# A two-member attention block on eight cores: later loads of the feed-forward weights, and small moves in TensorE's order

### What is the reference?

```python
# x (16, 112, 320), context (16, 375, 192); 20 heads of 16; feed-forward width 1280
h1 = _ln(x, n1_g, n1_b)
x = _attn(h1, h1, q1, k1, v1, o1_w, o1_b, heads) + x
h2 = _ln(x, n2_g, n2_b)
x = _attn(h2, context, q2, k2, v2, o2_w, o2_b, heads) + x
h3 = _ln(x, n3_g, n3_b)
proj = h3 @ ff_w1 + ff_b1
a, g = jnp.split(proj, 2, axis=-1)
ff = a * jax.nn.gelu(g, approximate=False) @ ff_w2 + ff_b2
return ff + x
```

### What does the change do?

The first feed-forward weights (`w1`) are asked for only when the maxima of both members' self-attention are ready (`doubled` 2), the second (`w2`) and its bias when the first maxima of cross-attention are (`doubled` 3); the small `b1` rows are asked for ahead of both. Four fillers become one. The third tile of context values of member 0 goes ahead of `heads_return(0, 0)`, with the banks exchanged to suit. `heads_return(1, 0)` goes ahead of the last turn of maxima, `heads_columns(1, 0)` ahead of its split. In two rounds the split comes behind the fourth maximum of its group, not the third.

```diff
-    ("tc00", "b7", "ta00"), ("w02", "b5", "tb00"), ("sd1a", "Sa", "ma1a"), ("sd1b", "Sb", "ma1b"), ("o00", "b6", "c10"),
-    ("w10", "b7", "tc00"), ("se1a", "Sa", "sd1a"), ("se1b", "Sb", "sd1b"), ("pd1", "b4", "tm01"), ("pe1", "b5", "w02"),
+    ("w02", "b6", "c10"), ("tc00", "b7", "ta00"), ("sd1a", "Sa", "ma1a"), ("sd1b", "Sb", "ma1b"), ("o00", "b5", "tb00"),
+    ("w10", "b7", "tc00"), ("se1a", "Sa", "sd1a"), ("se1b", "Sb", "sd1b"), ("pd1", "b4", "tm01"), ("pe1", "b6", "w02"),
...
-    ("tm14", "b7", "x9r1"), ("tc10", "b5", "ta10"), ("pc6", "b4", "tb10"), ("o10", "b6", "pc5"), ("s8a", "Sa", "s7a"),
+    ("tc10", "b5", "ta10"), ("tm14", "b7", "x9r1"), ("pc6", "b4", "tb10"), ("o10", "b6", "pc5"), ("s8a", "Sa", "s7a"),
...
+                sp.dma_start(b1_rows[:], b1.rearrange("o (t p) -> (o t) p", p=128)).then_inc(b1_loaded, 16)
+
+                sp.wait_ge(doubled, 2)
                 load_tiles(w1_s, w1, D, w1_loaded)
                 sp.dma_start(w1_s[64:128, 2], w1[256:D]).then_inc(w1_loaded, 16)
+                sp.wait_ge(doubled, 3)
                 sp.dma_start(w2_s[:], w2.rearrange("(k p) m -> p k m", p=128)).then_inc(w2_loaded, 16)
                 sp.dma_start(b2_s[:], b2_rows).then_inc(w2_loaded, 16)
-                sp.dma_start(b1_rows[:], b1.rearrange("o (t p) -> (o t) p", p=128)).then_inc(b1_loaded, 16)
...
                 norm_turn(0, 1)
-                keep_busy(4)
+                keep_busy(1)
...
                 max_turn("tm01")
+                context_values(0, 2)
                 heads_return(0, 0)
-                context_values(0, 2)
                 self_scores("sd1", 1, range(4))
...
+                heads_return(1, 0)
                 cross_turn(4)
-                heads_return(1, 0)
                 cross_values(6)
...
                 for p in (2, 3):
-                    for r in (2, 3, 0):
-                        take_cross_maxima(2 * p + 2, r)
+                    take_maxima_of(2 * p + 2)
                     split_negmax(f"tm1{p}")
-                    take_cross_maxima(2 * p + 2, 1)
                     take_maxima_of(2 * p + 3)
                     double_cross_maxima(p + 1)
                 divide_heads(1, 0, 0)
                 divide_heads(1, 0, 1)
+                heads_columns(1, 0)
                 split_negmax("tm14")
-                heads_columns(1, 0)
```

### Where does the old version spend its time?

How to read it: one execution, slowest core, us unless ns; L and a number is a source line. 1 busy time by engine, 2 the same in 40 slices (tenths; PEclk the granted TensorE clock), 3 DMA queues, 4 the chain that set the end, 5 groups by cost and what they waited for, 6 DMA issues and landing times.

```text
span 133.4 us, 3193 instructions; the slowest of 8 cores (131.1 to 133.4 us)
## 1 busy us (share of the span) xinstructions
PE 125.0 (94%) x1349; PEld 90.1 (68%) x1349; DVE 61.4 (46%) x166; ACT 42.1 (32%) x97; POOL 8.2 (6%) x19
## 2 busy tenths in 40 slices
PE   5999999999859999999999999998999999999991
PEld 2366665766636774585877878587887689678860
DVE  5770276216605718887377886362444502221111
ACT  4030721352142340356255555362611001210110
POOL 0470000000001000010000000040001200000000
PEclk9999999999999999999999999999999999999999
DMA  4999999999991000000000000000000000001001
GB/s 108 173 270 214 239 259 370 358 200 214 200 298 37 0 0 5 0 0 2 5 0 5 0 5 0 5 0 5 0 0 0 5 0 2 0 0 43 5 0 43
DMA packets 5552, 10.24 MB, mean 77 GB/s; under 512 B 1116, under 2 KB 4514, under 8 KB 5154
## 3 DMA queue, kind: packets, MB, share of 16 engines
q1 hardware_dynamic: 5266, 9.88, 29.8%
q10 hardware_dynamic: 272, 0.15, 0.4%
HBM read 9.74 MB, written 0.29 MB: 75 GB/s over the span
## 4 chain that ended last, share of the span: by engine, by line
PE 55%; issue 35%; DVE 6%; POOL 2%; DVEq 0%; POOLq 0%
PE ps L309 9%; PE ps L497 9%; PE ps L518 8%; PE ps L300 5%; PE ps L269 5%; PE ps L317 4%; PE ps L505 3%; PE ps L371 2%; DVE mx L859 2%; PE ps L277 2%; PE ps L430 2%; PE ps L483 1%; PE ps L334 1%; DVE mx L871 1%; POOL rstd L1047 1%
## 5 line engine op out<-in xcount | busy, mean ns | idle before, releaser
L733 ACT ACTIVATE probs<-ps 125x672 f32<-125x672 f32 (+2 forms) x28 | 19.0, 702 | 21.4 <-PE ps L399 11.1
L871 DVE TENSOR_REDUCE mx<-ps 112x1 f32<-112x375 f32 x40 | 19.8, 542 | 3.8 <-PE ps L380 3.7
L497 PEld LDWEIGHTS ps<-hT,w_s 128*128 128x128 f32 x128 | 17.6, 191 | 2.3 <-issue 1.1
L497 PE MATMUL ps<-hT,w_s 128*128 128x112 f32 (+1 forms) x128 | 18.7, 297 | 0.4 <-issue 0.4
L380 PE MATMUL ps<-k2T,q2T 32*112 32x375 f32 x80 | 16.1, 505 | 0.2 <-ACT q2T L707 0.2
L929 DVE SCALAR_TENSOR_TENSOR uT<-ps,b_s,gl 128x112 f32<-128x112 f32 (+1 forms) x16 | 5.1, 357 | 19.2 <-ACT gl L749 19.2
L399 PE MATMUL ps<-q2T,k2T 32*125 32x112 f32 x240 | 13.7, 272 | 0.0
L749 ACT ACTIVATE gl<-ps,b_s 128x112 f32<-128x112 f32 (+1 forms) x16 | 5.2, 374 | 27.0 <-PE ps L505 27.0
L399 PEld LDWEIGHTS ps<-q2T,k2T 32*125 32x125 f32 x240 | 13.0, 183 | 0.0
L518 PE MATMUL ps<-w_s,uT 128*112 128x320 f32 x40 | 12.2, 444 | 0.0
L1047 POOL TENSOR_TENSOR rstd<-var_eps,neghalf 112x1 f32<-112x1 f32 x6 | 3.5, 578 | 94.9 <-DVE var_eps L817 94.9
(11 more groups left out here) (92 smaller groups left out, 146.9 us busy)
## 6 DMA issues: line engine op xcount, KB each, us to landing
w_s<-in_w SPq DMA_DIRECT2D x1, 2560.0 KB, 15.0
w_s<-in_w SPq DMA_DIRECT2D x1, 1600.0 KB, 24.1
w_s<-in_w SPq DMA_DIRECT2D x2, 640.0 KB, 19.4
wkq_s<-in_wkq SPq DMA_DIRECT2D x2, 320.0 KB, 6.2
wvo_s<-in_wvo SPq DMA_DIRECT2D x1, 640.0 KB
wqo_s<-in_wqo SPq DMA_DIRECT2D x2, 320.0 KB
ctxT<-in_ctx_t SPq DMA_DIRECT2D x2, 187.5 KB, 6.6
wkv_s<-in_wkv SPq DMA_DIRECT2D x1, 320.0 KB, 8.2
```

Of the source, the lines that this page charges most:

```text
L497: pe.matmul(ps[:, psum.bank(use) + half, j * w:j * w + w], w1_s[:, kt, half * F + 128 * (2 * i + j):half * F + 128 * (2 * i + j) + 128], h ...
L733: psum.empty(act.activation(probs[0:keys, slot_of(name), 2 * half:2 * half + 2, 0:width], ps[0:keys, 2 * half:2 * half + 2, 0:width], ACT. ...
L871: psum.empty(dve.tensor_reduce(mx[:, maxima_of(f"tm1{k // 2}"), r, k % 2:k % 2 + 1], ps[0:N, psum.bank(use), 0:J], AX.X, ALU.max), use)
```

### How fast was the old version?

| | |
|---|---|
| time, median of 2 | 136.34 us (136.16 to 136.53) |
| profiled execution, its own time | 135.21 us |
| its span, slowest core | 133.4 us |
| spans of the cores | 131.1 to 133.4 us |
| TensorE (PE) busy | 125.0 us, 94% |
| VectorE (DVE) busy | 61.4 us, 46% |
| ScalarE (ACT) busy | 42.1 us, 32% |

### Did it help?

Change in run time: -2.4%.

| | before | after |
|---|---|---|
| time, median | 135.57 us (134.19 to 137.49, 10 executions) | 132.01 us (131.82 to 132.34, 11 executions) |
| ratio | | 0.976 (95% interval 0.972 to 0.979) |
| spans of the cores, profiled execution | 131.1 to 133.4 us | 129.5 to 130.4 us |
| PE busy, slowest core | 125.0 us | 123.3 us |

The kernel became 2.4% faster, outside the forecast range (133.0 to 135.9). The spread went too: the kernel before varied over 3.3 us, the one after over 0.5 us. Ratios here compare fast executions alone, with those left out that lie over 1.5% above the shortest of their kernel, while medians of single kernels hold all their executions.

A forecast was written before the change was run, and what follows sets the result against it. TensorE, busy in 94% of the span, was taken to bound the kernel. 136.3 less 1.0 (fillers and order) less 1.0 (loads) gave 134.3 us; predicted 134.4 us, range 133.0 to 135.9.

The forecast's parts named there:

- the later splits: Splits of maxima moved later, in a stretch where TensorE hardly waits: given nothing.
- the wait in the self scores: Second self-attention's scores: TensorE's 1.7 us wait on "issue", read as an instruction fetch sharing DMA with weights; 1.0 us counted.
- The fillers: Start of kernel: without three of four fillers the first projection starts near 8.2 instead of 8.48 us, 0.3 us won.
- The context values ahead of the turn back: Context values placed ahead of the turn back fill the 0.5 us in which TensorE waits for the divided heads.
- The earlier turn back and copy in cross-attention: Ahead of the second projection: heads_columns ahead of the last split takes the 0.2 us wait there.
- The strongest way to a slower kernel: Later w1 and w2 traffic meets two fetches, each held up 1.7 us or more: 137.0 us; chance of slower 0.03.

### Why was the prediction wrong in size?

**The outcome and its main cause.** The kernel went from 135.57 to 132.01 us, ratio 0.976 (0.972 to 0.979). The main cause is the later loading of the feed-forward weights: alone on the kernel before, it gave ratio 0.986 (0.977 to 0.994) and brought the slowest span in the trace from 133.4 to 131.4 us; the moves in TensorE's order and the later splits bring the rest, to 130.4 us. The share depends on which executions are compared: the median of 133.33 us with the loads alone stands 3.0 us under the median of the kernel before on the same chip (136.30), and 1.4 us under that kernel's four shortest executions. The loads act through TensorE's instruction fetches. With 5.4 MB of weights in the queue, instruction packets of 16 KB that otherwise arrived at 17.5 to 24 us and at 28.5 to 30 us arrived at 20.5 to 27 us and at 33.5 to 36 us, TensorE waited on six of eight cores for nothing else that the profile shows, and the slowest core set the time. With the whole change but the old load order all eight cores waited again, 0.7 to 3.1 us, and the ratio was 0.994 (0.988 to 1.000). In all fifteen such waits of three traces TensorE went on 2.7 to 3.5 us after the half microsecond in which the late packet was seen; that it had run out of instructions is read from this.

**The direction and the mechanism were right.** I had forecast a gain, and had named the wait in the self scores that the profile puts down to "issue" as an instruction fetch held up by the weights, from three facts: the DMA engines were full until 41 us, one core had no such wait, and the spans differed by 2.3 us. The runs bear out this reading: without weights in the queue at that time no core had the wait, and with them back all eight had it.

**The step that failed most is the size of that wait.** Of the 2.4 us between the forecast (134.4 us; the sum itself gave 134.3) and the measured 132.01 about 1.1 are this term. I counted 1.0 of the 1.7 us, for fear that w1, in flight again from about 36 us, would meet the fetch. It did not: the fetch came at 28.5 to 29.5 us, in the quiet stretch, and the next one, under w1's traffic, came at 38.5 to 40 us on four cores and at 43.5 to 45 us on the other four, but made no wait. And the wait cost more than its row says. The scores took 3.42 us with it and 1.32 us without, so 2.10 us went for a listed idle time of 1.66: the row counts the gap between two matmuls, while the last scores behind the gap also ran by themselves, without overlap. On each of the five cores with this wait in the scores the loss was 0.42 to 0.44 us above the row; with the old loads under the new order, where seven cores had the wait between the scores and the projection, it was 0.07 us or less above it.

**The wait was a lottery, and I took one draw for its size.** I subtracted terms read from an execution of 135.21 us from a median of 136.34 us of two others. Ten executions of the kernel before gave 134.19 to 137.49 us, with a median of 135.57, so 0.8 us of the miss is the starting value. In the trace the cores differ by how late their packets come, and the slowest of eight sets the time, so a median can hold a longer wait than the traced one. From the traced execution and the lengths measured afterwards, 135.21 - 2.10 - 1.2 = 131.9 us comes out, near the measured 132.01.

**The fillers: 0.3 us forecast, 0.1 us or less found.** With four of them back the kernel took 132.18 us against 132.01, which is within the spread of the executions, and the first projection started 0.12 us later, counted from the landing of x (0.06 without a core that waited for its own weights). I had let the projection start as soon as VectorE's first tile of normed columns, a third of its 0.99 us, was done. On one core it starts 0.54 us after VectorE does with one filler (7.96 to 8.50 us) and 0.58 us with four (7.54 to 8.12 us), so the four already ended close to the moment at which TensorE could go on. TensorE's start hangs on when x lands, which differs by up to 1 us from core to core.

**The context values ahead of the turn back: 0.5 us forecast, 0.55 found.** The turn of the maxima to the next scores takes 1.95 us in place of 2.50. The listed wait was for one thing alone, the divided heads, and TensorE had independent work to put ahead of it, so the term could be read straight from the row of waits.

**The earlier turn back and copy in cross-attention: 0.2 us forecast, 0.31 found.** The stretch from the first turn of heads to the projection fell from 4.39 to 4.08 us. No run separates the turn back ahead of the maxima's turn from the copy ahead of the split.

**The later splits: nothing forecast, 0.31 us found.** With only the splits put back, TensorE needed 8.94 us from the third turn of maxima to the first turn of heads, as before the change, and 8.63 us with them later. I had given nothing because TensorE hardly waits there (busy 12.94 of 13 us). In this stretch small matmuls overlap, and TensorE is listed as busy for 8.93 of the 8.94 us before and for 8.62 of the 8.63 us after, so a chain that runs slower hides in it. A likely path is that the split, 0.33 us of VectorE, stood ahead of the fourth reduction, whose PSUM bank the next scores and maxima wait for; that path is argued from the code, only its worth was measured.

**The strongest way to a slower kernel did not come.** I had feared that the later traffic would meet two fetches in place of one and cost more than 1.7 us. It did meet them: on every core one packet came in w1's traffic at 38.5 to 45 us and another at its end, at 47.5 to 52 us, and no core waited. The early fetch is the sensitive one: with w1 asked for at once one core waited 0.74 us at 30 us and the median rose to 133.04 us. In the change as made it came at 17.5 to 24 us, and no core waited for it.

### What carries over to other kernels?

A wait on "issue" on some cores of a kernel and not on others, while large loads fill the DMA engines, can be time to be won: let loads that are needed late start late, behind a semaphore, and look in the DMA view whether an instruction packet then comes earlier. Not every late packet costs time: here one that came 5 us later than on other cores made no wait. Take the size of such a wait from the length of the whole stretch on a core that has it and one that has not, and its typical worth from the spread of several executions. In a stretch of overlapping short matmuls, a high busy share is no proof that nothing can be won; compare the distance between landmarks.

### What did the runs show of the hardware that I had not expected?

- With weights in the queues an instruction packet came several microseconds later, and by a different amount on each core (33.5 to 36.0 us for the same packet, against 28.5 to 29.5 us without). TensorE resumed 2.7 to 3.5 us after the start of the half microsecond in which the packet was seen: in the kernel before at 38.95 after 36.0 us and 30.47 after 27.0, with the old load order in the new kernel at 38.16 after 35.5 and 32.29 after 29.5, with w1 at once at 30.03 after 27.0.
- The Trainium skill, page "DMA: Bandwidth & Descriptors", section "Queues, rings and completion order", says that each DMA engine takes turns between the queues that have work, a packet at a time. By that rule the fetch need not wait for the whole queue of weights, and it did come in the middle of their traffic in the kernel before, on all eight cores. Why it is then late by 4 to 7 us no run here shows, nor why in the kernel after the early packet came at 24.0 us on one core, 3 us after the queues had gone quiet.
- Behind the two longest waits TensorE's clock was lower for some microseconds. In the kernel after with the old load order core 0 waited 3.12 us up to 32.29 us; its windows of 32 to 34, 34 to 36, 36 to 38 and 38 to 40 us show (length, busy us and instructions of PE, PEld, DVE, ACT and POOL, then the granted clock, DMA share and GB/s):

```profile
32.00:34.00 2.00, 1.71 (x45) 1.53 (x49) 0.00 (x0) 0.53 (x1) 0.00 (x0) 0.81 1.03 196
34.00:36.00 2.00, 2.00 (x26) 1.45 (x18) 1.53 (x2) 0.25 (x1) 0.00 (x0) 0.50 1.05 344
36.00:38.00 2.00, 1.96 (x7) 1.11 (x6) 1.63 (x6) 0.21 (x1) 0.00 (x0) 0.84 0.98 306
38.00:40.00 2.00, 1.69 (x15) 1.14 (x15) 0.35 (x2) 0.43 (x2) 0.00 (x0) 1.00 0.14 39
```

A clock of 0.50 is the lower level, 1.2 GHz. This core ended at 134.7 us where six cores of the same execution ended at 130.5 to 131.5 us. Core 3, behind its wait of 2.05 us up to 38.16 us, shows 0.73 from 38 to 40 us and 0.50 from 40 to 42 us, and ended at 133.2 us. With the waits of 1.66 us in the kernel before and 1.60 us on core 2 of this one, the clock stayed at 1.00. No run here separates the lowered clock from the wait itself, so its own cost is not given.
